# Moving the bound of the values behind the first softmax shift of an attention kernel

### What does this kernel compute?

```python
x = x + _layernorm(attn(_layernorm(x)))       # x: 4 x 512 x 128 float32
x = x + _layernorm(ffn(_layernorm(x)))
# attn, 16 heads of 64:
q = (_ln(x, lnq_s, lnq_b) @ Wq + bq)          # 128 -> 1024; k and v alike
scores = einsum('bhqd,bhkd->bhqk', q, k) / sqrt(128)
mask = triu(full((S, S), -999.0), k=S - 1)
p = softmax(scores + mask)
h = einsum('bhqk,bhkd->bhqd', p, v) @ Wo + bo + x
return gelu(_ln(h, lnm_s, lnm_b) @ W1 + b1) @ W2 + b2 + h
```

### Which lines change?

On VectorE the maximum of the values' weights and the scales made from the bound go behind the first shift; the first pair's maxima stand ahead of them, and the second queries' remainder ahead of the first shift. The remainder of the first value tile goes into the loop, behind the second pair's first maxima. On TensorE the matmul of the bound goes behind the first half of the first shifted products. On ScalarE the first value tile's high half goes behind the first two exponentials. No operation is added or left out.

```diff
--- before.py
+++ after.py
@@ -309,6 +309,11 @@
                         high, low = zvh[:, tile(t)], zvl[:, tile(t)]
                         ins = split_product(ps[:, st_bank("v", n), :], ((high, wvh[:, part]), (high, wvl[:, part]), (low, wvh[:, part])))
                     ins.then_inc(s["v_out"], 1)
+
+                def value_bound():
+                    pe.wait_ge(s["zb_made"], 1)
+                    pe.wait_ge(s["w_top_made"], 1)
+                    pe.matmul(ps[:, BOUND, 0:1], zb_wide[:], w_top[:], start=True, stop=True).then_inc(s["bound_out"], 1)
 
                 def score_maxima(j, t):
                     u = j % SLOTS
@@ -446,9 +451,6 @@
                 warm_up(KEY_PRODUCTS)
                 score_maxima(0, 0)
                 score_maxima(0, 1)
-                pe.wait_ge(s["zb_made"], 1)
-                pe.wait_ge(s["w_top_made"], 1)
-                pe.matmul(ps[:, BOUND, 0:1], zb_wide[:], w_top[:], start=True, stop=True).then_inc(s["bound_out"], 1)
                 value_tile(0)
                 whole_queries(1)
                 whole_keys(1)
@@ -457,6 +459,8 @@
                 for i in STEPS:
                     if is_pair(i):
                         shifted(i, 0)
+                    if i == 0:
+                        value_bound()
                     if is_pair(i + 1):
                         score_maxima(i + 1, 0)
                     if i == 0:
@@ -673,7 +677,6 @@
                 act.activation(wvh[:, 1], wv[:, 512:AHD], ACT.Copy).then_inc(s["wvh_made"], 1)
                 queries_in(1)
                 keys_in(1)
-                values_hi(0)
                 act.activation(wvh[:, 0], wv[:, 0:512], ACT.Copy).then_inc(s["wvh_made"], 1)
 
                 for i in STEPS:
@@ -681,6 +684,7 @@
                         exp(i, 0, 0)
                         exp(i, 0, 1)
                     if i == 0:
+                        values_hi(0)
                         values_hi(1)
                     if is_pair(i):
                         phi_part(i, 0)
@@ -932,16 +936,15 @@
                     dve.tensor_reduce(low_size[:, g:g + 1], halves[:, :, 0], AX, ALU.max).then_inc(s["low_sized"], 1)
 
                 queries_lo(0)
-                dve.wait_ge(s["wv_in"], 16)
-                dve.tensor_reduce(w_top[:], wv[:], AX, ALU.max, apply_absolute_value=True).then_inc(s["w_top_made"], 1)
                 keys_lo(0)
                 maxima(0, 0)
                 maxima(0, 1)
+                queries_lo(1)
+                shift_rows(0)
+                dve.wait_ge(s["wv_in"], 16)
+                dve.tensor_reduce(w_top[:], wv[:], AX, ALU.max, apply_absolute_value=True).then_inc(s["w_top_made"], 1)
+                keys_lo(1)
                 value_scales()
-                shift_rows(0)
-                queries_lo(1)
-                keys_lo(1)
-                values_lo(0)
 
                 for i in STEPS:
                     if i >= 2:
@@ -949,6 +952,8 @@
                             values_lo(n)
                     if is_pair(i + 1):
                         maxima(i + 1, 0)
+                    if i == 0:
+                        values_lo(0)
                     if i == 1:
                         values_lo(3)
                     if is_pair(i + 1) and i:
```

### What does the profiler show before the change?

How to read it: one execution, slowest core, us unless ns; L and a number is a source line. 1 busy time by engine, 2 the same in 40 slices (tenths; PEclk the granted TensorE clock), 3 DMA queues, 4 the chain that set the end, 5 groups by cost and what they waited for, 6 DMA issues and landing times.

```text
span 102.4 us, 2561 instructions; the slowest of 8 cores (100.9 to 102.4 us)
## 1 busy us (share of the span) xinstructions
PE 92.0 (90%) x987; PEld 71.6 (70%) x987; DVE 78.2 (76%) x169; ACT 65.6 (64%) x110; POOL 52.1 (51%) x61
## 2 busy tenths in 40 slices
PE   4989859999988999999999999999999998999900
PEld 1364525886866898887979987999566467899700
DVE  1767989788966998998989969582598746865862
ACT  0548775989796798978898893997038019464200
POOL 4350899457939839879398793000200312533520
PEclk9999999999999999999999999999999999999997
DMA  1977349999799940000000000000000000000001
GB/s 58 147 235 193 126 144 291 228 270 251 77 398 417 406 176 6 0 0 0 6 0 0 10 0 0 6 0 6 0 0 0 0 0 0 3 6 0 0 6 51
DMA packets 3637, 9.01 MB, mean 88 GB/s; under 512 B 670, under 2 KB 2216, under 8 KB 3624
## 3 DMA queue, kind: packets, MB, share of 16 engines
q1 hardware_dynamic: 3024, 8.65, 29.4%
q10 hardware_dynamic: 600, 0.17, 0.7%
HBM read 5.81 MB, written 0.13 MB: 58 GB/s over the span
## 4 chain that ended last, share of the span: by engine, by line
PE 65%; DVE 13%; DMA 8%; issue 6%; ACT 2%; POOL 1%; SPq 1%; POOLq 1%; DVEq 0%
PE ps L265 12%; PE ps L361 11%; DMA wv<-in_wv 8%; PE ps L535 5%; PE ps L388 5%; PE ps L328 4%; PE ps L427 4%; PE ps L390 4%; PE ps L391 4%; DVE negp L878 3%; PE ps L411 3%; PE ps L354 3%; PE ps L401 2%; DVE p L1053 2%; PE ps L366 2%
## 5 line engine op out<-in xcount | busy, mean ns | idle before, releaser
L792 POOL TENSOR_TENSOR plo<-p,phi 128x512 f16<-128x512 f32 x26 | 29.7, 1166 | 10.8 <-ACT phi L635 10.8
L878 DVE TENSOR_REDUCE negp<-ps 128x2 f32<-128x1024 f32 x16 | 19.5, 1224 | 4.9 <-PE ps L328 2.8
L626 ACT ACTIVATE p<-ps 128x512 f32<-128x512 f32 x32 | 17.3, 595 | 6.3 <-PE ps L361 3.8
L635 ACT ACTIVATE phi<-p 128x1024 f16<-128x1024 f32 (+1 forms) x17 | 17.1, 1011 | 0.8
L361 PE MATMUL ps<-q,k 64*128 64x256 f32 x192 | 15.4, 282 | 0.1
L361 PEld LDWEIGHTS ps<-q,k 64*128 64x128 f32 x192 | 14.2, 186 | 1.1 <-ACT p L626 0.3
L388 PE MATMUL ps<-val,phi 128*128 128x65 f16 x128 | 13.3, 193 | 0.0
L390 PE MATMUL ps<-val,phi 128*128 128x64 f16 x128 | 13.2, 194 | 0.0
L391 PE MATMUL ps<-val,plo 128*128 128x65 f16 x128 | 13.2, 192 | 0.0
L388 PEld LDWEIGHTS ps<-val,phi 128*128 128x128 f16 x128 | 11.7, 96 | 1.1 <-issue 0.3
L390 PEld LDWEIGHTS ps<-val,phi 128*128 128x128 f16 x128 | 11.8, 97 | 0.1
(11 more groups left out here) (158 smaller groups left out, 211.7 us busy)
## 6 DMA issues: line engine op xcount, KB each, us to landing
wf<-in_wf SPq DMA_DIRECT2D x3, 768.0 KB, 8.8
wfr<-wf SPq DMA_DIRECT2D x3, 768.0 KB, 14.1
wv<-in_wv SPq DMA_DIRECT2D x1, 512.0 KB, 7.8
wf<-in_wf SPq DMA_DIRECT2D x1, 512.0 KB, 12.4
wo<-in_wo SPq DMA_DIRECT2D x1, 512.0 KB, 15.3
wfr<-wf SPq DMA_DIRECT2D x1, 512.0 KB, 12.7
wqk<-in_wk SPq DMA_DIRECT2D x2, 192.0 KB, 8.0
wqk<-in_wq SPq DMA_DIRECT2D x2, 192.0 KB, 7.9
```

The costliest lines, as they stand in the source:

```text
L626: act.activation(p32[:, c, h, :], ps[:, st_bank("s", n), :], ACT.Exp, scale=1.0 / ROOT)\
L635: act.activation(phi[j % 2][:, c, h, :], p32[:, c, h, :], ACT.Copy).then_inc(s["phi_made"], 1)
L792: pool.tensor_tensor(plo[j % 2][:, c, h, :], p32[:, c, h, :], phi[j % 2][:, c, h, :], ALU.subtract)\
L878: dve.tensor_reduce(negp[:].rearrange("p (h w) -> p h w", h=2)[:, :, t], ps[:, bank:bank + 2, :], AX, ALU.max, negate=True).then_inc(s["ma ...
```

### How long did it take before?

| | before |
|---|---|
| median of 3 runs | 103.83 us (103.8 to 104.31) |
| profiled execution, its own time | 104.3 us |
| its span on the slowest core | 102.4 us |
| TensorE (PE) busy | 92.0 us, 90% of the span |
| VectorE (DVE) busy | 78.2 us, 76% |
| ScalarE (ACT) busy | 65.6 us, 64% |
| GpSimd (POOL) busy | 52.1 us, 51% |
| granted TensorE clock, mean of a core | 0.979 to 0.993 |

### Faster or slower?

The kernel now needs 3.5% more time.

The changed kernel takes 107.7 us (median of 4, 107.27 to 108.1) against 103.81 us (median of 4, 103.52 to 104.31): a ratio of 1.035 (95% interval 1.031 to 1.039), 3.7 us slower. The forecast was slower, at 104.6 us. Each ratio here is to executions of the kernel before from the same session, and leaves out executions in which the cores of one die took longer at a lower clock.

The account below looks back on a forecast made before the run. The kernel was taken as bound by a three-engine chain in the first pair, then by TensorE; the second score products' 0.6 to 0.9 us delay would reach the end: 104.6 us, range 103.9 to 105.3.

Parts of the forecast that it names:

- the earlier shift would turn into idle TensorE: Ahead of the second value tile: the first shift's gain, about 1.4 us, becomes 1.6 us of idle TensorE.
- The last link of that wait: First value tile's split: high half (0.68 us) behind both exponentials, then the remainder (0.74), frees the bank at about 17.75 us.
- The delay was said to reach the end: Behind the second pair's score products: nothing has slack to absorb the 0.6 to 0.9 us delay.
- The delay of the second score products: Second pair's second score products on TensorE: start at 18.7 to 19.0 us, not 18.13; 0.6 to 0.9 us late.
- The gain of the shift: First shift and first shifted products: about 1.4 us earlier, 13.95 us instead of 15.35; less on cores whose first products come later.
- The strongest way to the other side: First value tile's remainder comes early enough, maxima 1.1 us earlier set the pace: 102.8 us; faster by over 0.5% had 0.09.
- these maxima, put 1.1 us earlier: Second pair's first maxima on VectorE: end near 17.0 us instead of 18.08.

### Why was the prediction wrong?

**The main cause.** TensorE stood idle for 1.99 us ahead of the second value tile, and behind that idle stretch its granted clock fell to 1.2 GHz for 3.4 us on seven cores and for 6.8 us on one. The second value tile waited for the PSUM bank of the first, which was free only when the first had been split. With a bank of its own for that tile, the changed kernel took 104.06 us instead of 107.7, a ratio of 0.999 to the kernel before. With the idle stretch filled by products that nobody uses, and no instruction more, it took 105.21 us. So of the 3.5% that the change costs the kernel, 1.2% is left with the wait alone and the other 2.3% comes with the clock: some 1.2 and 2.4 us. Core by core the shares differ. Counted from the first score product, the second pair's shifted products came at 13.3 us with the stretch filled, which is 1.8 us later than before on six cores and 0.8 and 1.2 us on cores 0 and 7. The low clock added another 1.5 to 1.8 us on seven cores and 2.4 us on core 4, which had the long stretch and was the slowest.

**What held.** The forecast was that the earlier shift would turn into idle TensorE, because the second value tile has to wait for the remainder of the first. It did: the idle stretch was put at 1.6 us and measured 1.99, and the start of the value tile on core 0 was put 8.0 us after the first score product and came at 8.3. The last link of that wait was another than forecast, which went through the exponentials and the high half on ScalarE. In the changed kernel the high half of core 0 ended at 17.51 us, but the remainder began only at 17.76, right behind the second pair's first maxima in VectorE's own queue, and these stand behind the weights' reduction, the second keys' remainder and the scales.

**What held on six cores.** The delay was said to reach the end, as TensorE has no slack behind it. From the second pair's shifted products to the fourth pair's it took 13.4 us on every core after the change; before, 13.4 us on five cores and 13.7 on core 6, but 14.5 on cores 0 and 7, the two slowest. On these two TensorE stood idle ahead of a score product of the fourth pair, and the profile shows nothing that it waited for. Core 0 before:

```profile
31.17 0.39 PE L328 MATMUL ps<-k,q 64*128 64x512 f32 x1 [0.81 <-issue]
```

The profiled execution of the changed kernel has no such stretch, so on cores 0 and 7 about 1.1 us of the delay did not reach the end. With the second value tile in a bank of its own in the kernel before, core 4 has 0.80 us at the same product, so it comes and goes without the change. Its cause was not tried.

**The step that failed.** The delay of the second score products was added up from durations at full clock, 0.6 to 0.9 us on core 0 and up to 1.5 us on others, and taken to the end as it was. Nothing in the sum stood for what the new idle stretch would do to TensorE itself. The products behind it ran at half the clock: the pair of score products took 0.80 us instead of 0.50, and from the second value tile to the second pair's shifted products it took 6.7 us on core 0 and 7.6 on core 4, against 5.3 before. With the idle stretch filled it took 5.2 for the same work. With the clock held, the time was 105.21 us, just inside the forecast range of 103.9 to 105.3, so the missing term is what took the time out of it. The delay itself was sized well on core 0 (0.8 us with the clock held) and too small on six cores (1.8 us). That the kernel then lost only 1.2 us owes something to luck: the two slowest cores before, 0 and 7, were late by only 0.8 and 1.2 us here, and had the idle stretch of unknown cause as well.

**The gain of the shift was over-read.** The first shift was put 1.4 us earlier, from the rows of core 0. Counted from the first score product, it was 1.2 us earlier on core 0 but only 0.4 on six cores, since only cores 0 and 7 had waited for the values' weights. The forecast did say that other cores gain less and lose up to 1.5 us, but the likeliest time was built on core 0. At the start of the second value tile those six cores were 2.0 us late, and core 0 1.2.

**The strongest way to the other side** was that the maxima would set the pace and the time be 102.8 us. Where they did set it, with the bank wait taken away, the kernel was no faster: 104.06 us with the change, and 104.11 us for the kernel before with the same bank. VectorE still reduces the weights (1.21 us) ahead of the second pair's first maxima, only behind the shift and no longer ahead of it. So these maxima, put 1.1 us earlier, ended 0.7 us earlier on core 0 (7.6 against 8.3 us after the first score product) and no earlier on core 4 (7.4 against 7.3). With the bank wait taken away they let the second score products start 7.5 us after the first ones, against 7.4 before. The change moved the reduction from one link of a chain to the next link of the same chain.

**Which half of the change did it.** Either one does. The late split of the first value tile alone, on the kernel before, left 2.30 us of idle TensorE and took 108.05 us. The late maximum and bound alone left 1.52 us and took 107.52 us. I had held the place of the split for the cause and the late bound for a minor one, worth 1 to 2 us; that was wrong because each opens an idle stretch in front of the same value tile, and on most cores the clock falls behind either.

### What carries over to other kernels?

When a reordering opens an idle stretch on a TensorE that runs at full clock, price the stretch and also the products behind it at half the clock; here the second term cost the kernel 2.4 us beside 1.2. An operation moved off the front of a queue is worth something only if it also leaves the chain: look for the next wait that it stands ahead of, and for the buffer that its result sets free. Where such a wait stays, filling it with unused products gave more here (105.2 us) than shortening it from 1.99 to 1.52 us (107.5 us), but only once the program did not grow.

### What did the runs show of the hardware?

- 1.52 us of idle TensorE was followed by a granted clock of 1.2 GHz on six of eight cores and not on the other two, in one execution of one program. Where the clock fell, the low stretch lasted 3.4 us or 6.8 us. With the late maximum and bound alone, the second pair's shifted products came 8.7 us after the first pair's on the two cores that kept the clock (12.90 less 4.19), 10.2 on four cores, and 11.3 to 11.5 on two: the fall cost 1.5 us or 2.6 to 2.8 us. On some cores it fell during the idle stretch (core 4 after the change: 0.50 from 18 to 19 us, with the value tile starting at 18.86), on others only 0.2 to 1.5 us after work had begun again (core 0 after the change: value tile at 18.55, 1.00 from 18 to 19 us, 0.51 from 19 to 20).
- In the kernel before, the same engine was idle for 0.8, 0.3 and 0.7 us within 5 us on core 0, and the clock stayed at 1.00 until the tail.
- Adding 8 or 18 executed TensorE instructions (with one more wait) brought a tenth instruction packet, and with it the last store of the output landed in 2.9 to 4.3 us instead of 1.6 on 15 of 16 cores; with the count unchanged both were as before. That hid a gain of about 2 us. By the Trainium skill, Runtime: NRT & Kernel Launch, section "Instruction fetch mechanics", instructions are refilled in blocks of 16 KiB; the step from 9 to 10 packets and from 0.15 to 0.16 MB agrees. Why the extra packet comes together with the late store was not tried.
